# Routing by token tile inside the first attention, and plain fp32 products for the gate and the shared expert

## The edit

The norm, gate, choice, ranks and scatters of a tile become parts that are put into the steps of the attention (`route_parts`); what is left when the attention's 23 steps have run goes on in the block behind it (`finish_dispatch`). Chunks are two tiles instead of four. The gate's logits and the shared expert take unsplit fp32 operands. The shared expert is no longer one of the split matrices (32 instead of 34), and the padding copies are issued behind all weight loads.

```diff
+def route_parts(nc, ctx, c, i):
+    CT = 2
+    STATS, NORM, CHOOSE, RANK, SEND = 8, 10, 14, 15, 16
+    turned = c.ps[:, 7, 0:D]...
...
+        def send(t):
+            pool.wait_ge(s.listed, t // CT + 1)
+            for j in range(TOP):
+                nc.gpsimd.indirect_dma_start(out=c.xs_dram, ...)
+        return [(SEND, NT, send)]
...
+        def turn(t):
+            pe.wait_ge(s.xn_ready, t + 1)
+            if t >= CT:
+                pe.wait_ge(s.exp_ready, t // CT)
+            if t >= 5:
+                pe.wait_ge(s.ranks_read, (t - 3) // CT)
+            for k in range(KT):
+                mm = nc.tensor.transpose(turned[:, k, :], c.XS[:, t, k * P:(k + 1) * P], c.ident[:, :])
+        def score(t):
+            pe.wait_ge(s.xt_ready, t + 1)
+            for k in range(KT):
+                mm = nc.tensor.matmul(logits[:, t % CT, :], xt[:, t % 2, k, :], gw[:, k, :], ...)
+        def rank(ch):
+            pe.wait_ge(s.run_ready, CT * (ch + 1))
+            pe.wait_ge(s.exp_ready, min(ch + 2, CH))
...
+        return [(NORM + 1, NT, score)], per_chunk(RANK, rank), [(NORM, NT, turn)]
 def head_attention(...):
-            pipelined(pool, NT, 4, [(2, high), (0, squares), (3, fill)])
+            staggered(flat([(2, high), (0, squares), (3, fill)]), 0, 7)
+            route.prepare_gpsimd(pool)
+            staggered(flat([(2, high), (0, squares), (3, fill)]) + route.gpsimd(pool), 7, STEPS)
...
             for w in range(UNITS):
+                stages += flat([(AHEAD, score(w)), (AHEAD + (w < LATE), weigh((w - LATE) % UNITS))])
+                if w == 0:
+                    stages += scores_of_route
+                if w == 2:
+                    stages += ranks_of_route
                 if w == 5:
+                    stages += flat([(0, sum_heads), (0, turn_context)]) + turns_of_route
...
-            pipelined(dve, NT, 4, [(0, norm), (3, low), (2, scale), (AHEAD + 2, finish), (1, floor)])
+            r0, r1, r2, r3, r4, r5, r6 = route.vector(dve)
+            staggered(flat([(0, norm)]) + r0 + flat([(3, low)]) + r1 + flat([(2, scale)]) + r3 + flat([(AHEAD + 2, finish)]) + r5
+                      + flat([(1, floor)]) + r6 + r2 + r4, 0, STEPS)
+def finish_dispatch(nc, c, i, route, begin):
...
+            for e in range(EXPERTS):
+                if e >= RAW:
+                    sp.wait_ge(w_low, e - RAW + 1)
+                load_expert(sp, i, e, raw[:, e % RAW, :], raw_in[e % RAW])
...
+            route.pad_sync_wait(sp)
+            for e in range(0, EXPERTS, 8):
+                rows[:] = values(...)
+                for row in rows:
+                    sp.dma_start(c.xs_dram[bass.ds(row, P), :], c.xs_dram[EXPERTS * REGION:, :]).then_inc(padded, 16)
...
+                    mm = nc.tensor.matmul(gu(t), xt[:, t % 2, k, :], sw[:, k, 0:2 * F_SH], ...)
...
+                    mm = nc.tensor.matmul(acc(t), turned_act[:, t % 2, n, :], sw[0:F_EXP, n, 2 * F_SH:], ...)
...
+            rest_of(scores + ranks + turns)
+            route.count_tensor(pe)
+            route.place_tensor(pe)
+            pe.wait_ge(s.packing, 7)
+            staggered([(1, NT, gate_up), (3, NT, down), (2, NT, turn_act), (0, NT, turn_x)])
...
+            rest_of(rstds + exps + [(begin + 1, 6, lambda n: high(n))])
+            staggered([(0, 13, lambda n: high(6 + 2 * n)), (1, NT, curve), (3, NT, keep_y), (0, 13, lambda n: high(7 + 2 * n)),
+                       (2, NT, keep_act), (0, NT, keep_x), (4, NT, store)])
...
+            rest_of(sum(groups, []) + [(begin + 1, 6, lambda n: low(n))])
+            route.place_vector(dve)
+            route.pack_vector(dve)
+            staggered([(0, 13, lambda n: low(6 + 2 * n)), (1, NT, multiply), (0, 13, lambda n: low(7 + 2 * n))])
```

More of the change, by code:

```diff
@@ L33 @@
 NOWHERE = 1 << 16
-SPLIT_AFTER = 27
 HEAD = 8
@@ L230, in head_attention @@
         SLOTS = 4
+        route = route_parts(nc, ctx_of_route, c, i)
+        x_ready = route.x_ready
         c.CT = sb("CT", [P, NT, KT, P])
@@ L305, in spill @@
                 sp.dma_start(x_dram[t], c.X[:, t, :]).then_inc(spilled, 16)
-            pipelined(sp, NT, 4, [(1, load_heads), (0, store), (AHEAD + 3, spill)])
+            route.prepare_sync(sp)
+            staggered(flat([(1, load_heads), (0, store), (AHEAD + 3, spill)]))
             sp.wait_ge(spilled, 16 * (NT + 5))
@@ L427, in exponential @@
                 return of_tile
+            rstds, exps = route.scalar(act)
             stages = []
             for w in range(UNITS):
-                stages.append((AHEAD, exponential(w)))
+                stages += flat([(AHEAD, exponential(w))])
+                if w == 2:
+                    stages += exps
                 if w == 3:
-                    stages.append((1, invert))
+                    stages += flat([(1, invert)])
                 if w == 5:
-                    stages.append((0, keep_turned))
-            pipelined(act, NT, 4, stages)
+                    stages += flat([(0, keep_turned)])
+                if w == 6:
+                    stages += rstds
+            staggered(stages, 0, STEPS)
         @block.vector
@@ L633, in values, with load_expert @@
     return nc.values_load_multi_w_load_instructions(at, engines=[engine], min_val=0, max_val=largest)[1]
-def load_expert(sp, i, n, raw, loaded):
+def load_expert(sp, i, e, raw, raw_in):
     halves = raw[:, 0:KT * 2 * F_EXP].rearrange("p (k n) -> p k n", k=KT)
[L640 to L650, removed]
@@ L667, in route_and_dispatch @@
-        gw = sb("gw", [P, KT, EXPERTS])
-        gw_high, gw_low = sb("gw_high", [P, KT, EXPERTS], F32R), sb("gw_low", [P, KT, EXPERTS], F32R)
+        s, W = route.s, c.W
         RAW = 2
         raw = sb("raw", [P, RAW, SLICE])
[L671 to L700, removed]
@@ L714, in route_and_dispatch @@
[L714 to L718, removed]
+        sw = sb("shared_w", [P, KT, SLICE])
+        turned_act = sb("turned_act", [F_EXP, 2, 2, P])
+        y = sb("y", [P, 2, D])
@@ new lines, in finish_dispatch @@
+        xt = route.xt
+        silu = route.wide[:, 0:2 * F_SH].rearrange("p (r f) -> p r f", r=2)
+        gated = route.wide[:, 2 * F_SH:4 * F_SH].rearrange("p (r f) -> p r f", r=2)
+        raw_in, clear, sw_in, padded = [sem(f"raw_in{n}") for n in range(RAW)], sem("clear"), sem("sw_in"), sem("padded")
+        w_high, w_low = sem("w_high"), sem("w_low")
+        y_stored = [sem("y_stored0"), sem("y_stored1")]
+        turned, xt_ready, gu_ready, silu_ready, gated_ready, a_turned, at_ready, down_done, y_ready = (
+            sem("sh_" + n) for n in ("turned", "xt_ready", "gu_ready", "silu_ready", "gated_ready", "a_turned", "at_ready",
+                                     "down_done", "y_ready"))
@@ L719, in route_and_dispatch @@
+        turn = lambda t: c.ps[:, t % 2, 0:D].rearrange("p (k w) -> p k w", k=KT)
+        gu = lambda t: c.ps[:, 2 + t % 2, 0:2 * F_SH]
+        at = lambda t: c.ps[0:F_EXP, 4 + t % 2, 0:2 * P].rearrange("p (n w) -> p n w", n=2)
         acc = lambda t: c.ps[:, 6 + t % 2, 0:D]
-        tiles = lambda ch: slice(CT * ch, CT * (ch + 1))
-        ROUTE_STEPS = 15
+        rest_of = lambda stages: staggered(stages, begin, max(steps_of(stages), begin + 1))
         block = ctx.enter_context(nc.Block())
@@ L725, in _ @@
         def _(sp):
-            sp.dma_start(gw[:, :, :], i["L0_ffn_gate_w"].rearrange("(k p) e -> p k e", p=P)).then_inc(gw_in, 16)
             sp.wait_ge(clear, 1)
             rows = []
[L729 to L739, removed]
+            for e in range(EXPERTS):
+                if e >= RAW:
+                    sp.wait_ge(w_low, e - RAW + 1)
+                load_expert(sp, i, e, raw[:, e % RAW, :], raw_in[e % RAW])
+                if e == 1:
+                    for k in range(KT):
+                        part = slice(P * k, P * (k + 1))
+                        sp.dma_start(sw[:, k, 0:F_SH], i["L0_ffn_sg"][part, :]).then_inc(sw_in, 16)
+                        sp.dma_start(sw[:, k, F_SH:2 * F_SH], i["L0_ffn_su"][part, :]).then_inc(sw_in, 16)
+                        sp.dma_start(sw[0:F_EXP, k, 2 * F_SH:], i["L0_ffn_sd"][F_EXP * k:F_EXP * (k + 1), :]).then_inc(sw_in, 16)
+            route.pad_sync_wait(sp)
+            for e in range(0, EXPERTS, 8):
+                rows[:] = values(nc, mybir.EngineType.SP, c.padding[0:1, e:e + 8], EXPERTS * REGION - P)
+                for row in rows:
+                    sp.dma_start(c.xs_dram[bass.ds(row, P), :], c.xs_dram[EXPERTS * REGION:, :]).then_inc(padded, 16)
             sp.wait_ge(padded, 16 * EXPERTS)
@@ L745, in _ @@
             pool.wait_ge(clear, 1)
-            nc.gpsimd.memset(before_f, 1.0).then_inc(made, 1)
-            nc.gpsimd.memset(every[:, :], 1.0).then_inc(made, 1)
-            nc.gpsimd.memset(one[:, :], 1.0).then_inc(made, 1)
-            nc.gpsimd.memset(run[:, 0, :], 0.0).then_inc(made, 1)
-            nc.gpsimd.iota(base_i, pattern=[[REGION, EXPERTS]], base=1, channel_multiplier=0).then_inc(made, 1)
```

(115 more changed lines are left out.)

421 lines of the change are left out of this document (257 added, 164 removed).

## What the kernel has to compute

```python
# x: (32, 64, 256); 32 experts of width 96, the best 6 for each token; shared expert of width 192
x = x + tanh(g_xattn[0]) * L0_xattn(layernorm(x), ctx, ctx)      # per-head l2norm, softmax(5 q.k), 8 rows to a head
h = layernorm(x)
scores = sigmoid(h @ gate_w)
topk_w, topk_i = top_k(scores, 6)
topk_w = topk_w / (sum(topk_w) + 1e-20)
combine = sum(one_hot(topk_i, 32) * topk_w)
g, u = einsum('td,edf->tef', h, wg), einsum('td,edf->tef', h, wu)
routed = einsum('tef,efd,te->td', silu(g) * u, wd, combine)
shared = silu(h @ sg) * (h @ su) @ sd
x = x + tanh(g_ffn[0]) * (routed + shared)
# layer 1 follows
```

## Baseline

| | |
|---|---|
| median of 3 executions | 933.72 us (911.18 to 934.47) |
| profiled execution, its own time | 912.83 us |
| its span | 911.1 us |
| mean granted TensorE clock | 0.829 |
| TensorE matmul busy | 672.0 us (74%) |
| VectorE busy | 542.5 us (60%) |
| ScalarE busy | 410.7 us (45%) |
| GpSimd busy | 336.5 us (37%) |

### One profiled run, no edit

How to read it: one execution, slowest core, us unless ns; L and a number is a source line. 1 busy time by engine, 2 the same in 40 slices (tenths; PEclk the granted TensorE clock), 3 DMA queues, 4 the chain that set the end, 5 groups by cost and what they waited for, 6 DMA issues and landing times. The chain is left out here.

```text
span 911.1 us, 16522 instructions
## 1 busy us (share of the span) xinstructions
PE 672.0 (74%) x4633; PEld 485.9 (53%) x4633; DVE 542.5 (60%) x1326; ACT 410.7 (45%) x773; POOL 336.5 (37%) x451
## 2 busy tenths in 40 slices
PE   1599999666154660799999999803777799779997
PEld 0232222255043550688888888702445678567775
DVE  4567888659823332356666666527995477764343
ACT  2599999651023342244544544402124455352222
POOL 4643441034777760155565555511220132110000
PEclk9799999855557575699999999955556999979999
DMA  5223443211378884455455454169550000000001
GB/s 184 82 73 103 132 146 117 99 29 60 109 235 254 242 251 133 115 151 158 142 153 155 149 155 143 26 258 299 211 222 0 1 1 0 1 1 14 10 23 46
DMA packets 98794, 106.66 MB, mean 117 GB/s; under 512 B 33717, under 2 KB 87050, under 8 KB 98080
## 3 DMA queue, kind: packets, MB, share of 16 engines
q1 hardware_dynamic: 85376, 77.82, 28.6%
q0 software_dynamic: 10752, 25.84, 7.7%
q10 hardware_dynamic: 2592, 2.10, 0.7%
HBM read 67.17 MB, written 47.13 MB: 125 GB/s over the span
## 5 line engine op out<-in xcount | busy, mean ns | idle before, releaser
L1080 POOL DMA_INDIRECT yt_dram<-XS,target x128 | 126.0, 984 | 129.7 <-ACT XS L1165 68.9
L426 ACT ACTIVATE probs<-ps 128x1024 f32<-128x1024 f32 x128 | 118.7, 1080 | 2.2 <-PE ps L373 2.2
L771 POOL DMA_INDIRECT xs_dram<-XS,slots x96 | 96.3, 1004 | 43.3 <-issue 29.0
L388 PE MATMUL ps<-probs,vals 128*32 128x256 f32 x1024 | 82.8, 397 | 0.4 <-ACT probs L426 0.4
L625 PE MATMUL ps<-big,xh 128*128 x256 | 77.3, 302 | 6.7 <-issue 6.6
L626 PE MATMUL ps<-big,xh 128*128 x256 | 72.9, 285 | 0.0
L627 PE MATMUL ps<-big,xl 128*128 x256 | 71.2, 278 | 0.0
L994 DVE TENSOR_TENSOR big<-raw,big 128x640 fp32r<-128x640 f32 x34 | 28.2, 833 | 71.0 <-ACT big L850 71.0
L850 ACT CAST big<-raw 128x640 fp32r<-128x640 f32 x34 | 24.4, 724 | 92.2 <-DMA raw<-L_ffn_wd 91.5
L1096 PE MATMUL ps<-ident,XS 128*128 128x128 f32 x256 | 40.3, 282 | 25.8 <-DMA XS<-xs_dram 25.8
L625 PEld LDWEIGHTS ps<-big,xh 128*128 128x128 f32 x256 | 49.9, 195 | 14.5 <-issue 14.3
(11 more groups left out here) (277 smaller groups left out, 1866.6 us busy)
## 6 DMA issues: line engine op xcount, KB each, us to landing
XS<-xs_dram SPq DMA_DIRECT2D x128, 134.5 KB
parts_in<-yt_dram SPq DMA_DIRECT2D x16, 768.0 KB, 5.6
xs_dram<-xs_dram SPq DMA_DIRECT2D x32, 134.5 KB
split_dram<-split SPq DMA_DIRECT2D x16, 256.0 KB, 2.4
k<-split_dram SPq DMA_DIRECT2D x64, 64.0 KB, 2.2
q<-split_dram SPq DMA_DIRECT2D x64, 64.0 KB, 2.2
raw<-L_ffn_wg SPq DMA_DIRECT2D x32, 96.0 KB
raw<-L_ffn_wu SPq DMA_DIRECT2D x32, 96.0 KB
```

Of the source, the lines that this page charges most:

```text
L388: mm = nc.tensor.matmul(mix(r)[32 * j:32 * j + 32, mine // 2, :], vals[:, r4, k, mine, j, :], probs[:, w - k + j // 2, j % 2, k, :], start ...
L426: nc.scalar.activation(probs[:, w, :, :, :], scores(w % 2), ACT.Exp, scale=ALPHA).then_inc(exped, 1)
L771: nc.gpsimd.indirect_dma_start(out=c.xs_dram, out_offset=bass.IndirectOffsetOnAxis(ap=slots[:, t, j:j + 1], axis=0), in_=c.XS[:, t, :], in ...
L1080: nc.gpsimd.indirect_dma_start(out=c.yt_dram, out_offset=bass.IndirectOffsetOnAxis(ap=target[:, s // 2 % META, s % 2 * 2 + n:s % 2 * 2 + n ...
```

## On the chip

Change in run time: +4.6%.

The changed kernel takes 954.17 us (median of 10 executions, 947.85 to 956.97) where the kernel before takes 931.26 us (10 executions, 910.38 to 935.22). The kernel before has executions near 912 and others near 934 us, and the ratio, 1.0456 with a 95% interval of [1.0415, 1.0498], goes by those near 912. The change made the kernel 4.6% slower. The profiled execution took 958.08 us, its span is 956.4 us at a mean granted clock of 0.795 (before: 912.83, 911.1 and 0.829).

What follows compares the result with a forecast made beforehand. The prediction took the weights, not the scatters, to bound the stage behind the attention: 38 us less there, 13 us more in the attention, net 25 us off 912.8, or 888 us, 8 in 10 between 866 and 914.

Steps and rivals of the forecast that it cites:

- 38 us less in the stage behind the attention: Between first attention and expert tiles: the stage takes 145 us instead of 183, with the weights as its longest chain.
- I count 13 us: In the attention: routing adds about 4 us of VectorE per tile, 0.5 us of ScalarE and new TensorE waits; 13 us longer.
- the rival: In the attention: the added work alone is too much for VectorE and TensorE; stated with the experiments, without a chance.
- The slower case of the prediction: Attention steps 8 to 20: TensorE's waits starve ScalarE 3 us each; stage stays at 165 us; 934 us; slower 0.08.
- the first part: Behind the attention: rest of routing, the table and the first six matrices take 45 us.
- 13 steps: Behind the attention: steps of two matrices and one shared tile, about 6 us each, 78 us in all.
- the copies: End of the stage behind the attention: the 32 padding copies, moved behind the weights, add an estimated 22 us.

## Afterwards

### Why the prediction was wrong

The prediction was 888 us, a gain of 25 us: 38 us less in the stage behind the attention, 13 us more in the attention. Measured are 954 us. The profiles show 46 us less in the stage behind the attention and 93 us more in the attention. The main cause of the outcome is that routing, put into the attention's steps, made its engines wait for each other inside a step and so took TensorE's clock from full to half: with nothing but the interleaving taken out again the attention's block ended at 181.6 us instead of 276.2, and the kernel took 921 us instead of 954.

**The step that failed: "I count 13 us" for the attention.** The sum took VectorE's added work (about 4 us a tile) and ScalarE's (0.5 us) and compared busy times with the step of 8.8 us. The added work was sized well: VectorE's routing records sum to about 4.5 us a tile, ScalarE's to 0.4. But the sum named new waits without a price of their own, and put the clock at nothing. The traces divide the 93 us thus: TensorE idle 22 us longer until the last mix product, 41 us for the same 1,536 records of scores and mix at a lower clock (175.1 us against 133.7), 18 us for the routing's own products and the sums product, and 12 us more from the last mix product to the block's end, where VectorE works on the routing.

**The loops.** In the kernel before, VectorE may run up to a step ahead of TensorE: it takes only results that TensorE wrote a step earlier. The change gives it two results of TensorE's current step, the turned tile (written behind six of the eight score products) and the ranks (behind three), and puts the first in front of all of VectorE's next step. VectorE then starts that step late; the attention's floor is the last of its old operations in it, ScalarE's logarithm waits for the floor, ScalarE's exponentials stand behind the logarithm, and TensorE's scores behind the exponentials. ScalarE waited 47 us for scores where it had waited 2 us. No work had to be removed to shorten this: with the floor moved to the front of VectorE's step the attention ended 15.5 us sooner, with the turned tile copied by ScalarE 13.1 us sooner (one profiled execution each, against the changed kernel's slowest; by the times the two gained 1.5% and 1.1%). With both, and the ranks read a step later, it was 41.8 us sooner and the kernel took 923 us; some 3 us of VectorE's work on ranks and 18 of 42 scatters had then moved behind the attention. This variant is called the loosened one below.

**The clock.** From 142 to 255 us the granted clock was 0.50 (the 1.2 GHz level), in the kernel before it was 1.00 (2.4 GHz) from 60 us to TensorE's last mix product at 174.5 us. It fell behind gaps of TensorE, and did not come back while TensorE ran on without a gap: in the loosened variant TensorE was busy 20.00 us in each of three windows of 20 us, at 0.50, with scores, mix and the routing's own transposes, gate and rank products. At half clock one unit of scores and mix starts every 1.55 us, at full clock 0.89; ScalarE's exponential takes 1.02. So TensorE takes over from ScalarE as the bound, and a step grows from about 9 us to over 13. That the clock is a cause of its own, and not only a mark of the waits, is shown by added work. With four useless products on the whole array (128 rows, 128 columns of weights), of 512 columns each, put into the changed kernel, the clock was at 1.00 for parts of the attention, scores and mix fell from 175.1 to 152.5 us, the attention ended 13.4 us sooner, 12.7 us of it behind the first of these products, and the kernel took 947 us, although TensorE stood idle 34.5 us instead of 27.4 up to its last mix product. One return of the clock in that execution, at 169 us, came before any of the four; what decides whether it returns stays open.

The Trainium skill, "TensorE: Matmul & The Clock Gate", section "What's actually happening", says that the throttled state is the default and that activity releases it. This case agrees in that the clock fell behind gaps of TensorE. For the return the measurement decides: 60 us in which the profile shows TensorE busy without a gap left the clock at 0.50 in the loosened variant.

**What the rival got right.** The other reading was that the added work itself is too much for VectorE and TensorE. As the main cause that was wrong: with the waits loosened and three spare products, a step at full clock took 9.3 us, 0.5 us over the 8.8 us that the prediction took for the kernel before. But the loosened variant still ended its attention at 234 us. VectorE was busy 18.5 of 20 us there from 100 to 120 us. TensorE still had gaps of 2.0 us, and of 2.1 and 2.6 us with the spare products, before VectorE's selection of the mix, and one of 1.4 us before ScalarE's exponentials, and the clock fell behind each of the four. That VectorE's load made the selection late is likely, but no run took work away from VectorE alone.

**The slower case of the prediction.** It named the first half of the mechanism, in-order waits of TensorE that starve ScalarE in the thirteen steps from 8 to 20, at 3 us each, 39 us and a time of 934 us, with a chance of 0.08 for slower by over 2%. The measured growth is 93 us: 22 us of it are TensorE's waiting, less than those 39, and on top of it come 41 us by the clock, which the sentence left out, and 30 us that are mostly the routing's own work, 18 us on TensorE and 12 us on VectorE at the end.

**The stage behind the attention: the right mechanism.** Seven tiles' scatters, 42 of 96, did move into the attention's block and 54 stayed, as predicted, and the weights with the padding copies behind them, not the scatters, ended the stage. Predicted 145 us, as 45 for the first part, 78 for 13 steps and 22 for the copies; measured 136.3. The first part took 34 us, not 45 (276.2 us to the first shared product at 310.6). The steps with two matrices and one shared tile took 5.2 us, not 6 (310.6 us to the first padding copy at 377.9, by 13). The padding copies took 34.6 us, not the estimated 22. The stage ended 16 us behind the last shared product, which started at 396.5 us; before, the copies ran between the weights and left no tail. With no interleaving at all the new form of this stage took 191.8 us against 182.5 us before, and there the last result of the shared expert was sent off at 360.4 us, 13 us before the stage's end at 373.4. That is more than the 9.3 us of difference, but no run took the tail away.

What stays open: how much of the 22 us of waiting would remain at full clock, since at half clock TensorE's own part of each loop is longer too; and what the attention costs with the waits gone altogether. The loosened variant with three spare products had the clock at full from 141 to 175 us and took 918 us, 0.25% over the kernel before, with the padding tail still in it; a version with the tail removed was not tried.

### What to carry to other kernels

Work that is put into the steps of a software pipeline has to be priced by its waits and the clock as well as by the busy time it adds: for every new semaphore ask whether its value comes from the same step of another in-order engine, and whether that engine waits for you later in that step. Take results a step late, and place what others wait for at the front of a step. Read the granted clock behind every gap of TensorE, and price the stretch behind it as well as the gap: here the clock fell at 142 us behind a gap of 1.7 us, and the rest of the attention, 113 us, ran at half clock. Leave cheap transfers between the loads they used to hide behind; a row of 32 of them at the end was 34.6 us.

### What the hardware showed

- The clock stayed at 0.50 for 60 us with TensorE busy in 20.00 of each 20 us (loosened variant, 160 to 220 us). Most of that time went to scores (32 rows) and mix (32 columns of weights); 8 transposes, 18 gate and 8 rank records on the whole array were among them.
- The clock fell behind gaps of 1.44 and 1.98 us in the loosened variant, and of 2.05 and 2.58 us in it with spare products. Behind a gap of 1.56 us in the changed kernel with spare products (the mix product at 176.71 us took 0.64 us) it did not fall, so the length of a gap alone did not decide it.
- The same sums product with the same products before it brought the clock back in one execution (0.64 us for the mix product at 169.92 us) and not in another (1.08 us at 170.53 us).
- Adding work made the kernel faster twice: four spare products of 512 columns 954 to 947 us (1.0456 to 1.0346 of the kernel before), three of 384 columns in the loosened variant 923 to 918 us (1.0095 to 1.0025). The clock was seen to return behind such a product (0.64 us instead of 1.08 for the same mix product at 204.20 us), but not behind every one.
- The Trainium skill, "PSUM — Partial Sum Buffer", section "PSUM bank collisions raise a hardware error", asks that engines be kept apart by bank and not by address. No run here shows such a collision; in the changed kernel the turned tile, the logits and the ranks share bank 7, and TensorE's transposes wait for ScalarE's and VectorE's reads of the other two.
